# Scattering the normalised rows themselves in the dispatch of a mixture of experts

### What does this kernel compute?

```python
x = x + xattn(layernorm(x), ctx_1024, mask, W_out)
xn = layernorm(x)                                  # the rows that are dispatched
q = tanh(einsum('btd,ed->bte', xn, proj_w) / 0.3)
logits = -((6.0 - einsum('btd,ed->bte', q, anchors)) * 0.5) / clip(routing_temp, 0.1)
topk_logits, topk_idx = top_k(logits, 2)
weights = softmax(topk_logits)                     # spread to the experts by one_hot
h = gelu(einsum('btd,edh->bteh', xn, w1))          # w1: 6 x 512 x 256
x = x + einsum('bteh,ehd,bte->btd', h, w2, expert_weights)
```

### What does the change do?

The table of token numbers (`perm_d`, `token`), the copy of the normalised rows in token order (`xn_d`, `xn2`) and the gathers by number are gone. The rows are normalised in place, in a ring `x2` of four blocks, once the stores of the block's x2 have landed, and GpSimd scatters each of a block's 512 rows (2 KB) twice, to its two places in `xs_d`. A slot of the ring is loaded again once the scatters that read it have landed. The regions are 128 rows longer and are filled up with 128 rows of zeros each, by direct transfers whose rows come from a table. The expert stage loads its tiles from `xs_d` by direct transfers. The places of block i-2 are now found at the end of iteration i, on VectorE, and the matmuls that count them stand ahead of the last projection on TensorE. The diff is cut to its core.

```diff
-    region = seq
+
+    region = seq + P
...
     x2_d = dram("x2_d", [nblk, 4, P, emb], F32)
-    xn_d = [dram(f"xn{b}_d", [seq, emb], F32) for b in range(batches)]
-    perm_d = dram("perm_d", [batches * rows, 1], I32)
-    xn_t = [xn_d[b].rearrange("(n t p) d -> n t p d", t=4, p=P) for b in range(batches)]
+    xs_d = dram("xs_d", [batches * rows, emb], F32)
     x2_rows = x2_d.rearrange("n t p d -> (n t) p d")
...
         atL = sb("atL", [P, 2, kchunks, blk], F32R)
+
+
+        x2 = sb("x2", [P, 4, 4, emb])
+        mid_base = cursor[0]
         atH = sb("atH", [P, 2, kchunks, blk], F32R)
-        mid_base = cursor[0]
-        xn2 = sb("xn2", [P, 2, 4, emb])
         x2T = sb("x2T", [P, 4, kchunks, P])
         mid_end = cursor[0]
-
-        x2 = sb("x2", [P, 2, 4, emb])
         woH = sb("woH", [P, kchunks, emb], F32R)
...
-            def load_rows(n):
-                if live(n, nblk):
-                    after(sp, x2_out[n % 2], 64 * (n // 2))
-                    after(sp, xn2_done, 4 * (n - 2) + 4)
-                    for t in range(4):
-                        sp.dma_start(x2[:, n % 2, t, :], x_t[n, t, :, :]).then_inc(xr_in[n % 2], 16)
+            def load_row(n, t):
+                if live(n, nblk):
+                    after(sp, scattered[n % 2][t], 32 * (n // 2 - 1))
+                    sp.dma_start(x2[:, n % 4, t, :], x_t[n, t, :, :]).then_inc(xr_in[n % 2], 16)
...
                     sp.wait_ge(add_done, 4 * n + t + 1)
-                    sp.dma_start(x2_d[n, t, :, :], x2[:, n % 2, t, :]).then_inc(x2_out[n % 2], 16)
-
-            def store_normed(n, t):
-                if live(n, nblk):
-                    sp.wait_ge(xn2_done, 4 * n + t + 1)
-                    b, m = in_batch(n)
-                    sp.dma_start(xn_t[b][m, t, :, :], xn2[:, n % 2, t, :]).then_inc(xn_out[n % 2], 16)
+                    sp.dma_start(x2_d[n, t, :, :], x2[:, n % 4, t, :]).then_inc(x2_out[n % 2], 16)
...
                 store_rows(i, 0)
-                store_normed(i - 1, 0)
-                store_normed(i - 1, 1)
                 store_rows(i, 1)
-                store_normed(i - 1, 2)
-                store_normed(i - 1, 3)
-                load_rows(i + 1)
+                load_row(i + 1, 0)
                 store_rows(i, 2)
+                load_row(i + 1, 1)
                 store_rows(i, 3)
+                load_row(i + 1, 2)
+                load_row(i + 1, 3)
...
                 sp.wait_ge(at_out[g], 16 * nblk)
-            sp.wait_ge(perm_zero, 16)
             middle_loop(sp, middle)
-            for p in range(2):
-                sp.wait_ge(xn_out[p], 64 * nblk // 2)
-            for p in range(2):
-                sp.wait_ge(scattered[p], 16 * 8 * (blk_per_batch // 2))
-            sp.wait_ge(tab_done, 3)
-            row_regs = [sp.alloc_register(f"row{k}") for k in range(TPI)]
+            row_regs = [sp.alloc_register(f"row{k}") for k in range(EXPERTS)]
+
+            def fill_up(b):
+
+                sp.wait_ge(tab_done, 4 * (b + 1))
+                sp.load(row_regs, tab_pad[0:1, b, :])
+                for e in range(EXPERTS):
+                    row = sp.snap(row_regs[e], min_val=0, max_val=batches * rows - P)
+                    sp.dma_start(xs_d[bass.ds(row, P), :], zeros[:]).then_inc(pad_zero[b], 16)
+
+            def scattered_all(b):
+                for p in range(2):
+                    for t in range(4):
+                        sp.wait_ge(scattered[p][t], 32 * (b + 1) * (blk_per_batch // 2))
...
-                sp.load(row_regs, tab_row[0:1, w:w + TPI] if isinstance(w, int) else tab_row[0:1, bass.ds(w, TPI)])
-                return [sp.snap(r, min_val=0, max_val=batches * rows - P) for r in row_regs]
-
-            def load_tokens(row, p, n):
-                after(sp, xg_in[p], 16 * n)
+                sp.load(row_regs[0:TPI], tab_row[0:1, w:w + TPI] if isinstance(w, int) else tab_row[0:1, bass.ds(w, TPI)])
+                return [sp.snap(r, min_val=0, max_val=batches * rows - P) for r in row_regs[0:TPI]]
+
+            def load_rows(row, w, p):
+                after(sp, xt_ready, w - 3)
                 apart(sp, s_sync)
-                sp.dma_start(pidx[:, p, :].bitcast(I32), perm_d[bass.ds(row, P), :]).then_inc(pidx_in[p], 16)
-
+                sp.dma_start(xg[:, p, :], xs_d[bass.ds(row, P), :]).then_inc(xg_in[p], 16)
+
+            sp.wait_ge(s_zero, 1)
+            fill_up(0)
+            scattered_all(0)
+            sp.wait_ge(pad_zero[0], 16 * EXPERTS)
             row = rows_from(0)
-            for k in range(-L_IDX):
-                load_tokens(row[k], k, 0)
+            for k in range(-L_X):
+                load_rows(row[k], k, k)
...
                         sp.wait_ge(x2_out[p], 64 * nblk // 2)
+                if isinstance(i, int) and i == LEAD - 1:
+
+                    scattered_all(1)
+                    fill_up(1)
                 if isinstance(i, int) and i == NT // TPI:
-                    for p in range(2):
-                        sp.wait_ge(scattered[p], 16 * 8 * (nblk // 2))
-                    sp.wait_ge(tab_done, 6)
-                if live(TPI * i - L_IDX, tiles):
-                    row = rows_from(TPI * i - L_IDX)
+                    sp.wait_ge(pad_zero[1], 16 * EXPERTS)
+                if live(TPI * i - L_X, tiles):
+                    row = rows_from(TPI * i - L_X)
                 for k in range(TPI):
-                    w, p, n = tl(i, k, L_IDX, 4)
+                    w, p, n = tl(i, k, L_X, 4)
                     if live(w, tiles):
-                        load_tokens(row[k], p, n)
+                        load_rows(row[k], w, p)
...
-            def gather(i, k, combine=True):
-
-                w, p, n = tl(i, k, 0, 4)
-                if live(w, tiles):
-                    pool.wait_ge(pidx_in[p], 16 * (n + 1))
-                    after(pool, xt_ready, w - 3)
-                    apart(pool, s_pool)
-                    b = w // NT if isinstance(w, int) else int(combine)
-                    nc.gpsimd.indirect_dma_start(xg[:, p, :], None, xn_d[b],
-                                                 bass.IndirectOffsetOnAxis(ap=pidx[:, p, :], axis=0)).then_inc(xg_in[p], 16)
-
             def middle(i):
...
-                if isinstance(i, int) and i > nblk:
-                    for k in range(TPI):
-                        gather(i - nblk - 1, k)
-
                 n = i - 3
                 if live(n, nblk):
-                    b, m = in_batch(n)
                     pool.wait_ge(place_done, n + 1)
-                    if n == 0:
-                        pool.wait_ge(perm_zero, 16)
                     apart(pool, s_pool)
-                    for k in range(2):
-                        for t in range(4):
+                    for t in range(4):
+                        for k in range(2):
                             nc.gpsimd.indirect_dma_start(
-                                perm_d, bass.IndirectOffsetOnAxis(ap=place_now[:, n % 2, k, t:t + 1], axis=0),
-                                token[:, m, t:t + 1], None).then_inc(scattered[n % 2], 16)
+                                xs_d, bass.IndirectOffsetOnAxis(ap=place_now[:, n % 2, k, t:t + 1], axis=0),
+                                x2[:, n % 4, t, :], None).then_inc(scattered[n % 2][t], 16)
...
                 for k in range(TPI):
-                    if not isinstance(i, int) or i > 1:
-                        gather(i, k, combine)
-
                     j, q = (i - C0 - 1, 1) if k == 0 else (i - C0, 0)
...
                 if live(n, nblk):
                     act.wait_ge(nmr2_done, n + 1)
-                    after(act, t2_ready, 4 * (n - 2) + t + 1)
-                    after(act, xn_out[n % 2], 64 * (n // 2))
-                    nc.scalar.activation(xn2[:, n % 2, t, :], x2[:, n % 2, t, :], ACT.Identity, bias=nmr2[:, t, :],
+                    act.wait_ge(x2_out[n % 2], 64 * (n // 2 + 1))
+                    nc.scalar.activation(x2[:, n % 4, t, :], x2[:, n % 4, t, :], ACT.Identity, bias=nmr2[:, t, :],
                                          scale=rstd2[:, t, :]).then_inc(xn2_done, 1)
...
                 dve.wait_ge(slot_done, n + 1)
-                after(dve, scattered[n % 2], 16 * 8 * (n // 2))
+                for t in range(4):
+                    after(dve, scattered[n % 2][t], 32 * (n // 2))
                 nc.vector.tensor_scalar(place_now[:, n % 2, :, :], place[:, 4 * n:4 * n + 4, :].rearrange("p t k -> p k t"),
...
                     dve.wait_ge(out_ready, 4 * n + t + 1)
-                    nc.vector.tensor_tensor(x2[:, n % 2, t, :], ps[:, B_OUT + t, :], x2[:, n % 2, t, :], ALU.add)\
+                    nc.vector.tensor_tensor(x2[:, n % 4, t, :], ps[:, B_OUT + t, :], x2[:, n % 4, t, :], ALU.add)\
                       .then_inc(add_done, 1)
...
                     after(dve, mv2_done, 4 * n)
-                    nc.vector.bn_stats(st2[:, t, :], x2[:, n % 2, t, :]).then_inc(st2_done, 1)
```

(56 more changed lines are left out.)

### What does the profiler show before the change?

The page is one execution under the profiler, slowest core; times in us unless marked ns, Lnnn a source line. Parts: engine busy times, 40 slices in busy tenths (PEclk is TensorE's granted clock), DMA queues, the critical chain, the costliest instruction groups (busy, mean ns, idle before and its releaser), DMA issues.

```text
span 825.0 us, 15640 instructions
## 1 busy us (share of the span) xinstructions
PE 641.6 (78%) x4084; PEld 507.7 (62%) x4085; DVE 501.4 (61%) x1035; ACT 356.4 (43%) x675; POOL 340.6 (41%) x468
## 2 busy tenths in 40 slices
PE   2779999999996989737658555899999998999200
PEld 2666666666552867535436445899999987888100
DVE  7468888888676548327246522555555567667465
ACT  4658777777666266206124221233333333332000
POOL 6643344443100146705617356222222445444474
PEclk9989999999999899958859567999999999999755
DMA  5898999998763797999999725556666688887787
GB/s 180 237 271 260 272 270 271 266 272 242 222 182 127 234 380 249 92 113 269 130 181 126 67 51 79 152 180 191 191 191 193 210 256 277 299 260 235 228 275 255
DMA packets 125334, 173.97 MB, mean 211 GB/s; under 512 B 23383, under 2 KB 59351, under 8 KB 125277
## 3 DMA queue, kind: packets, MB, share of 16 engines
q1 hardware_dynamic: 112188, 137.07, 62.1%
q0 software_dynamic: 13088, 36.22, 16.2%
HBM read 102.83 MB, written 69.88 MB: 209 GB/s over the span
## 4 chain that ended last, share of the span: by engine, by line
PE 38%; DMA 22%; issue 12%; DVE 12%; ACT 6%; POOL 5%; SPq 3%; DVEq 1%; POOLq 0%; ACTq 0%
DMA atL<-att_d 8%; DMA y_d<-ysb 5%; PE ps L1452 4%; PE ps L1395 3%; PE ps L1556 3%; PE ps L1557 3%; PE ps L1558 3%; PE ps L1579 3%; PE ps L1577 3%; PE ps L1578 3%; DVE nmax L1030 3%; PE ps L1545 3%; DMA xn_d<-xn 2%; DVE newton L1042 2%; ACT rden L886 2%
## 5 line engine op out<-in xcount | busy, mean ns | idle before, releaser
L732 POOL DMA_INDIRECT xg<-xn_d,pidx x74 | 71.7, 969 | 156.7 <-DMA pidx<-perm_d 119.2
L956 ACT ACTIVATE xgH<-ps 128x512 fp32r<-128x512 f32 x74 | 44.3, 598 | 129.7 <-PE ps L1545 129.7
L1556 PE MATMUL ps<-w1H,xgH 128*128 x296 | 91.0, 307 | 5.4 <-DVE xgL L1298 5.3
L1395 PE MATMUL ps<-kss,qst 98*128 98x256 f32 x512 | 82.2, 295 | 12.0 <-DVE nmax L1030 9.1
L1030 DVE TENSOR_REDUCE nmax<-ps 128x4 f32<-128x512 f32 x128 | 83.6, 675 | 10.5 <-PE ps L1395 10.5
L1558 PE MATMUL ps<-w1L,xgH 128*128 x296 | 84.5, 286 | 0.0
L1557 PE MATMUL ps<-w1H,xgL 128*128 x296 | 84.4, 285 | 0.0
L1395 PEld LDWEIGHTS ps<-kss,qst 98*128 98x128 f32 x512 | 69.7, 191 | 23.5 <-DVE nmax L1030 17.6
L784 POOL DMA_INDIRECT yg<-y_d,sidx x64 | 62.9, 983 | 41.8 <-issue 19.0
L1311 DVE COPY ysb<-ps 128x512 f32<-128x512 f32 x74 | 51.0, 690 | 41.2 <-PE ps L1579 29.6
L1298 DVE TENSOR_TENSOR xgL<-ps,xgH 128x512 fp32r<-128x512 f32 x74 | 51.1, 690 | 41.0 <-ACT xgH L956 40.9
(11 more groups left out here) (182 smaller groups left out, 1506.1 us busy)
## 6 DMA issues: line engine op xcount, KB each, us to landing
y_d<-ysb SPq DMA_DIRECT2D x74, 256.0 KB, 2.9
qst<-qhi_d SPq DMA_DIRECT2D x64, 256.0 KB, 3.7
xin<-in_x SPq DMA_DIRECT2D x32, 256.0 KB, 4.5
qhi_d<-qth SPq DMA_DIRECT2D x32, 256.0 KB, 4.4
qlo_d<-qtl SPq DMA_DIRECT2D x32, 256.0 KB, 4.6
qst<-qlo_d SPq DMA_DIRECT2D x32, 256.0 KB, 4.4
att_d<-atT SPq DMA_DIRECT2D x32, 256.0 KB, 2.2
atL<-att_d SPq DMA_DIRECT2D x16, 512.0 KB, 5.3
```

What stands on the lines that cost most here:

```text
L732: nc.gpsimd.indirect_dma_start(xg[:, p, :], None, xn_d[b], bass.IndirectOffsetOnAxis(ap=pidx[:, p, :], axis=0)).then_inc(xg_in[p], 16)
L1395: last = mm(ps[:, B_MX + t % 2, o:o + 2 * keys], qst[0:R_MAX, g, h, t * P:(t + 1) * P], kss[0:R_MAX, stack, c:c + 2 * keys], start=(h % 2 ...
L1556: mm(o, xgH[:, p, c, :], w1h[:, cols], start=(c == 0), stop=False)
```

### How long did it take before?

| what | us |
| --- | --- |
| median of 3 runs (lowest, highest) | 820.35 (818.58, 823.85) |
| the profiled execution, its own time | 826.78 |
| the profiled execution, its span in the trace | 825.0 |
| last two x2 rows of blocks 1, 2, 3 ready to store, at | 293.3, 314.6, 332.3 |
| the same of blocks 4, 5, 6, 7, at | 375.8, 392.1, 429.6, 443.9 |
| TensorE ends its routing work of the middle stage, at | 472 |
| first gather of rows for the experts issued, at | 479.75 |
| first tile transposes in the steady flow of the experts follow each other by | 3.47 |
| tiles transposed by 520 us (32 of the 296 transposes) | 8 |
| last `y_d` store issued, at | 771.4 |

### Did it help?

Change in run time: -6.8%.

| | before | after |
| --- | --- | --- |
| median of 10 runs each, us | 824.65 | 767.45 |
| lowest to highest, us | 818.58 to 828.56 | 765.49 to 770.41 |
| span of the profiled execution, us | 825.0 | 764.4 |
| DMA packets; of them under 512 B | 125334; 23383 | 119460; 11366 |
| HBM written, MB | 69.88 | 81.26 |

The ratio is 0.932, with a 95% interval of 0.929 to 0.935: the change takes 6.8% off. The table divides the 60.6 us between the two traces. Block 7 ends 45.6 us earlier (448.1 against 402.5), the 46.6 us of blocks 3 to 7 less 1.0 by which block 2 ends later. From there to the first tile of the experts it is 27.4 us instead of 35.1, a gain of 7.7. From the first to the last tile it is 267.0 us instead of 275.5, a gain of 8.5. What follows takes 67.5 instead of 66.3 us.

What follows compares the result with a forecast made beforehand. The prediction took the middle stage as bound by DMA transfers slowed by small scatters, the expert stage by TensorE. It summed 820 - 24 (middle stage) - 26 (earlier expert start) = 770 us, and predicted 772 us, range 750 to 802.

Steps and rivals of the forecast that it cites:

- The middle stage is bound by its transfers, and the small writes slow the others: Middle stage: full DMA engines move 323 GB/s without token scatters, 130 and 126 with them; blocks 3 to 7 need 129 us.
- 21 us for each block after the change, 24 us gained: Middle stage, blocks 3 to 7: 21 us a block with row scatters and new waits, 105 us in place of 129.
- The allowance for the new waits: Middle stage: normalisation waits for x2 stores, loads for the scatter three blocks back; 17 us a block becomes 21.
- its own bound of 17: Middle stage: about 5 MB per block at some 300 GB/s takes 17 us, before the new waits.
- Behind the middle stage the experts start at once, because the first batch is long scattered and its rows are loaded directly, 26 us gained: Between routing and experts: TensorE's steady tile flow starts at about 472 us instead of as if at 498.
- The cause given for this gain: Behind the middle stage: batch 0 scattered long before and direct loads replace the wait, number fetches and gathers; 26 us.
- The wait for the last normalised rows to land: Queue behind the middle stage: 20.0 us before fetching numbers, among the delays to be removed for 26 us.
- The expert stage is bound by TensorE and the end is untouched: Expert stage and program end: TensorE sets the pace, 3.47 us a tile; no gain counted here.
- The other side, slow row scatters that hold the ring and make 32 us a block: Middle stage: loads wait for scatters, costing 31 us, about 825 us total; slower by over 1% given 0.03.

### Why the prediction came out, and where its steps did not

The main cause of the measured 6.8% is that the change ends the scattering of 4-byte token numbers to neighbouring addresses. While such writes were under way, a packet of the direct transfers took about twice as long (179 instead of 86 ns), and blocks 3 to 7 of the middle stage, bound by their transfers, took 129.8 us instead of 83.2. The numbers that show this cause come from two copies of the kernel before with constant values scattered into an unread tensor. With 4-byte values 4 bytes apart these blocks took 130.9 us and the kernel 1.007 times the time before; with the same values 512 bytes apart they took 78.8 us, and the ratio was 0.925. The kernel before as it stands, with only its table entries moved 64 bytes apart, ran at 0.927, where the change ran at 0.932. Scattering the rows themselves is one way to be rid of the small neighbours, and not the source of the gain. This holds for the time behind block 7 too, as the steps below show.

Step by step:

- *The middle stage is bound by its transfers, and the small writes slow the others.* This held, and it was the step that carried the forecast. The full share of the DMA engines at 130 instead of 323 GB/s, from the iteration on in which the scatters begin, was the sign. The prediction left open what about these writes is dear, and size suggests itself. Size was wrong: 4-byte values 64 or 512 bytes apart, and 64-byte rows side by side, all gave 78.8 us for the five blocks. The Trainium skill (DMA: Bandwidth & Descriptors, Specifications) puts the least transfer for full rate at 512 B, with a read-modify-write below it. In these runs writes of 4 and 64 bytes left the stage at 78.8 us as long as their targets were 64 bytes or more apart, so being below 512 B is not what slowed the other transfers.
- *21 us for each block after the change, 24 us gained.* This term was mis-sized by half. A block took 16.6 us (83.2 by 5), and the stage gained 46.6. The allowance for the new waits was too large. GpSimd's 10 us of issuing overlap with the rest, the queue waited 20.1 us in all for scatters that free a slot of the ring, and the normalisation 13.9 us in all for stores; most of it was hidden. With the token scatters left out and none of these waits added, the blocks took 80.2 us, and with 4-byte values 512 bytes apart 78.8. So the row scatters and their waits cost 3 to 4.4 us more over the five blocks than the second copy of the rows and its waits, which the kernel before makes in their place. The prediction had set 4 us for each block over its own bound of 17.
- *Behind the middle stage the experts start at once, because the first batch is long scattered and its rows are loaded directly, 26 us gained.* This was mis-sized the other way, and its cause was another. The gain is about 15 us (60.6 less 45.6): 7.7 up to the first tile and 8.5 within the expert stage, less 1.2 at the end. The start was not at once. TensorE ended its routing at 423.7 us and got its first tile at 429.9. VectorE had the row table ready at 406.9, but the queue waits for four counts of one semaphore, of which the fourth is the output rows of the batch, at 417.4; then come the six fills with zeros, then the load. Inside the expert stage the queue stops once more, for the places and fills of the second batch, and issues its fills at 456.4. TensorE is busy for only 13.6 us of the 20 from 460 to 480 us, at a clock of 0.83, and two of its tile transposes come 9.2 and 7.0 us after the one before, in a flow of 3.47. Counted back from the first transpose of the steady flow by 3.47 us a tile, the flow begins 14.0 us after the routing (437.7 less 423.7), where it was 24.6 us in the kernel before (496.3 less 471.7; the prediction read 26).
- *The cause given for this gain.* From the end of block 7 to the end of the program it is 376.9 us in the kernel before and 361.9 in the changed one. With only the table entries moved 64 bytes apart, the second copy of the rows and the gathers by number still made, it is 356.7. With constant 4-byte values it is 379.3 at 4 bytes apart and 359.4 at 512. So the end of the small neighbouring writes brings this part of the gain as well, and no trace shows direct loads or the missing copy adding to it. The wait for the last normalised rows to land, which the prediction set out to remove with the copy, is the plainest case. It is there with the values 4 bytes apart (queue in 285 to 520 us; us in total, times, longest):

```profile
SPq L561 <- DMA xn_d<-xn: 18.8, 1, 18.8
```

and with the table entries 64 bytes apart it is not in the list, although the copy is made; at its place the queue waits for the output rows:

```profile
SPq L562 <- DVE out_row L1264: 13.9, 1, 13.9
```

- *The expert stage is bound by TensorE and the end is untouched.* This held. From 480 to 600 us TensorE is busy without a gap, and the stretch after the last tile takes 67.5 instead of 66.3 us.
- *The other side, slow row scatters that hold the ring and make 32 us a block.* It did not happen. The 40 scatters issued in 320 to 400 us landed in 5.7 us (median), beside direct transfers that still had 62.6% of the engines.

The two errors, 22.6 us too little in the stage and about 11 too much behind it, partly cancelled: 50 us of gain were summed, the traces differ by 60.6 and the medians by 57.2. The sum also started from 820 us, while the 10 runs of the kernel before gave 824.65. That 772 us came within 5 us of the measured 767.45 is in part luck.

The waits in question, as the changed kernel's queue had them in 285 to 520 us (engine, line, waited for: us in total, times, longest):

```profile
SPq L464 <- DVE x L1140: 62.9, 26, 8.8
...
SPq L544 <- DVE out_row L1239: 22.7, 2, 15.1
SPq L459 <- DMA xs_d<-x,place_now: 20.1, 14, 2.6
SPq L337 <- PE ps L1522: 5.0, 3, 2.8
SPq L568 <- DMA xs_d<-zeros: 3.2, 1, 3.2
```

The queue's longest wait behind the blocks (15.1 us) is put down to the output rows, which no load of rows needs.

### What carries over to other kernels?

When the DMA engines show a full share at less than half of the rate that the same transfers had a moment before, look for small writes that run beside them, even where their own packets take under 2% of the engines. Before a dispatch is redesigned, move the scattered values apart: here 4-byte entries 64 instead of 4 bytes apart, an edit of a few lines, were worth as much as the whole change. A wait that counts several results on one semaphore also waits for the last one, needed or not.

### What did the runs show of the hardware?

- 4-byte writes that land 4 bytes apart, issued as indirect scatters of 128 at a time, made the packets of the direct transfers on the same DMA engines take about twice as long: 176 and 179 ns instead of 82 to 86. The effect was gone at a distance of 64 bytes. Between 4 and 64 bytes nothing was tried. How such writes get in each other's way is open: no run looked inside. Nor did a run separate the distance of the values from the size of the region that they fill (0.12 MB at 4 bytes apart, 1.9 MB and more wherever the effect was gone).
- The small writes' own packets had 1.7% of the engines' time in the rows (704 packets in 1280 us, 31 ns each); 512 bytes apart such a packet took 12 ns (1.2% for 1280 packets). The rows of a queue don't show what it does to the others.
- The size of a scattered row hardly mattered: nothing, 4, 64 and 512 bytes, with targets 64 bytes or more apart, gave 78.8 to 80.2 us for the five blocks, and 2 KB, in the changed kernel, 83.2.
- TensorE's granted clock followed its waiting: 0.72 and 0.60 (mixtures of its levels 1.2 and 2.4 GHz) in windows of the kernel before in which it was busy for 5.1 and 11.5 of 20 us, and 1.00 throughout 320 to 400 us of the changed kernel.
